# The second attention of a four-layer kernel: another order for the uses of one PSUM bank, on three engines

## The chip, the cores and the metric

The kernel runs on one core of one Trainium2 chip. A time is the device time of one execution in microseconds (us). A NeuronCore has five engines that work side by side and wait for each other by semaphores: TensorE (PE, with its weight loads PEld), VectorE (DVE), ScalarE (ACT), GpSimd (POOL) and SyncE (SP).

## What is computed

Four layers follow each other on x of 16 sequences x 256 tokens x 128 features, all in float32: an attention with 16 heads (a), two local-attention layers with their feed-forward parts (the "ffn" stack), a second attention (b), and the ffn stack again. Each is added to x, after a layer norm. The change touches the second attention alone:

```python
def attn_b(x):                                   # x after a layer norm
    Q, K, V = x @ wq + bq, x @ wk + bk, x @ wv + bv        # 16 heads of 8
    def prep(t):
        h1 = tanh(t @ w1 + b1)                   # 8 -> 128, for each head
        return h1 @ w2 + b2                      # 128 -> 16: real and imaginary part of 8 codes
    qc, kc = complex(prep(Q)), complex(prep(K))
    q1, k1 = qc @ hadamard, kc @ hadamard
    qe, ke = real(R @ q1), real(R @ k1)          # R mixes neighbouring sequences, for each head
    qq, kk = sum(qe ** 2), sum(ke ** 2)
    s = qq[:, :, None, :] * kk[:, None, :, :]
    attn = softmax(s / s)                        # the same weight everywhere, but NaN where s is 0 or not finite
    return (attn @ V) @ wo + bo
```

Since s / s is 1 wherever it is defined, the kernel multiplies the mean of V by a weight that is 1 or NaN, and takes the least and the greatest norm of the keys (the bounds) to find which.

## The kernel before

`build` runs the stages one after the other, each in a block of its own, at whose end all engines meet: `setup`, `attention_a`, `local_stack` "l", `attention_b`, `local_stack` "m". Names of a stage begin with its letter, so b_ps is the PSUM tensor of the second attention.

`attention_b` (L1646) works on 8 groups of 2 sequences, 512 tokens each (`GROUPS`, `NT` = 4 tiles of 128 tokens). For each group:

- `normalise` (VectorE, L1952) writes the normed tokens, `turn` (TensorE, L1690) transposes them into the shared bank, `turned` (ScalarE, L1845) copies them to xT, `sum_tokens` (VectorE, L1970) sums them for V.
- `project(g, kind)` (L1701) multiplies xT by the weights of the keys (kind 0) or the queries (kind 1), again into the shared bank. `high` (ScalarE, L1854) rounds the result to the upper part of a two-part number, `low` (VectorE, L1960) reads the same bank for the rest.
- `hide(n)` (L1735) is 16 matmuls into the six banks 0 to 5, 8 times a group (`SETS`), the first four from the keys, the last four from the queries. ScalarE's `hide(u)` (L1864) takes the tanh of half of them in one instruction, so twice for each n. `encode(n)` (L1749) is 8 matmuls from the tanh into bank 6, read by `codes` (VectorE, L1994) after every second encode.
- `mix_codes(g, kind)` (L1771, eight matmuls), `square` (ScalarE, L1881), `norms` (L1782) and `normed` (ScalarE, L1889) make the norms of one kind, by way of the shared bank twice.
- `key_bounds` (VectorE, L2001 to L2004), `products` (L2013) and `weights` (L2024 to L2035) follow from the norms.
- `sum_values` (L1713), `mean_values` (VectorE, L1976, L1981), `values_out` (L1720) and its copy on ScalarE (L1872) make the mean of V times wo. `attend` (L1792) multiplies it by the weights, `residual` (VectorE, L2043) adds the result to x and then, in the same function, takes the layer-norm statistics of the new x (L417, L420), which only the next stage reads.
- GpSimd makes the mixing matrices (L1929) and adds the bias bo to x (L1933).

The shared bank is bank 7 of b_ps, named `X` in the code. In one group ten matmul steps write it: sum_values, values_out, mix_codes and norms of the queries of the group before, turn and both projections of the next group, mix_codes and norms of the keys of this group, and attend. Each of these has to wait until the one before it has been read by ScalarE or VectorE (or by both). The order on each engine is written out by hand: on TensorE a group is eight slots, each `hide`, then at most two uses of the shared bank, then the `encode` of the slot before. Every engine runs its own list in that order and stops at a semaphore that isn't there yet, with all that is behind it.

Of the kernel before, what the change touches and what calls it, by code (L numbers as in the profile page):

```python
# [1645 lines left out]
def attention_b(nc, w):  # L1646

    with ExitStack() as ctx:
# [5 lines left out]
        GROUPS = QB // NB  # L1654
# [21 lines left out]
        KEYS, QUERIES = 0, 1  # L1676

        with nc.Block() as block:
            @block.tensor
            def _(pe):  # L1680
# [12 lines left out]
                def project(g, kind):  # L1693
# [3 lines left out]
                    if kind == QUERIES:  # L1697
                        pe.wait_ge(s["low"], 2 * g + 1)
                        if g >= 1:
                            pe.wait_ge(s["squared"], 2 * g - 1)  # L1700
# [52 lines left out]
                def mix_codes(g, kind):  # L1753
# [5 lines left out]
                    if kind == KEYS:  # L1759
                        pe.wait_ge(s["low"], min(2 * (g + 1) + 1, 2 * GROUPS))  # L1760
# [14 lines left out]
                def norms(g, kind):  # L1775
# [4 lines left out]
                    if kind == KEYS:  # L1780
                        pe.wait_ge(s["low"], min(2 * (g + 2), 2 * GROUPS))
# [18 lines left out]
                for g in range(GROUPS + 1):  # L1800
# [3 lines left out]
                    encode(n - 1)  # L1804
                    hide(n + 1)
                    values_out(g)
                    encode(n)
                    hide(n + 2)
                    mix_codes(g - 1, QUERIES)
                    encode(n + 1)  # L1810
                    hide(n + 3)
                    norms(g - 1, QUERIES)
                    encode(n + 2)
                    hide(n + 4)
                    turn(g + 1)
                    encode(n + 3)
                    hide(n + 5)
                    project(g + 1, KEYS)
# [3 lines left out]
                    project(g + 1, QUERIES)  # L1822
# [10 lines left out]
            def _(act):  # L1833
# [61 lines left out]
                for g in range(GROUPS):  # L1895
                    u = 2 * SETS * g
                    hide(u)
                    hide(u + 1)
                    hide(u + 2)
                    values_out(g)  # L1900
                    hide(u + 3)
                    hide(u + 4)
                    square(g - 1, QUERIES)
                    hide(u + 5)
                    hide(u + 6)
                    normed(g - 1, QUERIES)
                    hide(u + 7)
                    hide(u + 8)
                    turned(g + 1)
                    hide(u + 9)  # L1910
                    hide(u + 10)
                    high(g + 1, KEYS)
# [4 lines left out]
                    high(g + 1, QUERIES)  # L1917
# [19 lines left out]
            def _(dve):  # L1937
# [99 lines left out]
                def residual(g):  # L2037
# [5 lines left out]
                    nc.vector.tensor_tensor(x, x, ps[:, X, :].rearrange("p (t n) -> p t n", t=NT), ALU.add).then_inc(s["x_out"], 1)  # L2043
                    dve.wait_ge(s["x_out"], g + 1)
# [6 lines left out]
                for g in range(GROUPS + 1):  # L2051
                    n = BLK * g
                    mean_values(g)
                    codes(n - 1)
                    normalise(g + 1)
                    codes(n)
                    products(g - 1)
                    codes(n + 1)
                    low(g + 1, KEYS)
                    sum_tokens(g + 1)  # L2060
                    weights(g - 1)
                    codes(n + 2)
                    low(g + 1, QUERIES)
                    key_bounds(g)
                    residual(g - 1)
        clear(nc, s)
# [50 lines left out]
```

## Time and profile before

| | |
|---|---|
| median of 3 runs | 2470.95 us (2470.70 to 2475.43) |
| the profiled execution | 2461.95 us |
| its span, first to last instruction | 2460.2 us |
| TensorE (PE) busy | 2229.4 us, 91% |
| VectorE (DVE) busy | 1855.6 us, 75% |
| ScalarE (ACT) busy | 1532.3 us, 62% |
| GpSimd (POOL) busy | 1299.8 us, 53% |
| second attention | from 1437 to 1695 us of the span |

A busy share is an average over stages with different limits. What a change within one stage is worth is read from the rows of that stage: which engine has no idle time left there, and by what its remaining idle time is ended. In the rows the matmuls carry modelled ends, and a matmul overlaps its neighbours by a little, so the distance from start to start is the better measure of what a step costs. An idle time is shown in brackets in front of an instruction together with the instruction that ended it.

### The profile page before, as it was taken

How to read it: one execution, taken by the hardware profiler on the slowest of the kernel's cores; microseconds unless marked ns; L12 is line 12 of the kernel's file. 1: busy time of each engine (PE TensorE's matmuls, PEld its weight loads, DVE VectorE, ACT ScalarE, POOL GpSimd, SP SyncE). 2: the span in 40 equal slices, each digit the busy share in tenths (PEclk: the TensorE clock that was granted, in tenths of full speed). 3: DMA queues.
4: the chain of work that ended last, by engine and by line, in shares of the span. 5: the costliest groups of instructions: out<-in, count | busy, mean ns of one | idle time of the engine just before them, and what ended most of it. 6: DMA issues, size and time to landing. Idle time of an engine off the chain costs nothing. (4 is left out here: it accounts for less than half of the span.)

```text
span 2460.2 us, 51505 instructions
## 1 busy us (share of the span) xinstructions
PE 2229.4 (91%) x18412; PEld 1309.9 (53%) x18412; DVE 1855.6 (75%) x4375; ACT 1532.3 (62%) x3710; POOL 1299.8 (53%) x1080
## 2 busy tenths in 40 slices
PE   1999999999979999999999879998899999999996
PEld 1565666656545555655555533333456565655553
DVE  6678777777678888888888625545888888887883
ACT  2566666666646666666666547773666666666663
POOL 0556566566556566665665400001666666666661
PEclk9999999999999999999999989999999999999999
DMA  4000000000000000000000000000000000000000
GB/s 143 1 2 1 1 1 1 2 1 1 1 1 1 2 2 1 2 1 2 2 1 2 1 1 1 1 1 1 1 2 2 1 2 2 1 6 10 6 6 13
DMA packets 14127, 14.16 MB, mean 6 GB/s; under 512 B 3194, under 2 KB 11572, under 8 KB 13876
## 3 DMA queue, kind: packets, MB, share of 16 engines
q1 hardware_dynamic: 13876, 10.87, 1.5%
q8 instruction: 150, 2.46, 0.4%
q14 instruction: 101, 0.83, 0.1%
HBM read 8.77 MB, written 2.10 MB: 4 GB/s over the span
## 5 line engine op out<-in xcount | busy, mean ns | idle before, releaser
L681 ACT ACTIVATE a_ex<-a_sc,a_neg_max 128x256 f32<-128x256 f32 x512 | 255.9, 502 | 129.9 <-DVE a_neg_max L765 129.8
L852 POOL TENSOR_TENSOR a_pr<-a_ex,a_inv 128x512 f32<-128x512 f32 x256 | 260.8, 1039 | 88.4 <-DVE a_inv L776 88.4
L1600 POOL TENSOR_TENSOR l_pr<-l_pr,l_inv 128x512 f32<-128x512 f32 x128 | 132.3, 1040 | 154.4 <-DVE l_inv L1433 154.3
L835 POOL TENSOR_TENSOR a_qk<-a_r 128x512 f32<-128x512 f32 x80 | 102.0, 1275 | 211.7 <-DVE a_r L742 211.7
L1600 POOL TENSOR_TENSOR m_pr<-m_pr,m_inv 128x512 f32<-128x512 f32 x128 | 132.3, 1039 | 147.4 <-DVE m_inv L1433 147.2
L765 DVE CUSTOM_DVE_ANT_0 a_sc<-a_ps,bias_a 128x256 f32<-128x256 f32 x512 | 193.1, 414 | 0.0
L1568 POOL TENSOR_TENSOR m_qk<-m_r 128x1024 f32<-128x1024 f32 x64 | 150.7, 2355 | 64.0 <-PE m_ps L977 40.8
L1568 POOL TENSOR_TENSOR l_qk<-l_r 128x1024 f32<-128x1024 f32 x64 | 150.8, 2355 | 62.6 <-PE l_ps L977 41.2
L1864 ACT ACTIVATE b_hidden<-b_ps,b_b 128x1024 f32<-128x1024 f32 x128 | 141.0, 1111 | 40.6 <-PE b_ps L1735 39.8
L1270 ACT ACTIVATE m_pr<-m_ps,m_neg_max 128x128 f32<-128x128 f32 x512 | 144.1, 377 | 7.9 <-DVE m_neg_max L1424 7.3
L1270 ACT ACTIVATE l_pr<-l_ps,l_neg_max 128x128 f32<-128x128 f32 x512 | 144.1, 377 | 7.9 <-DVE l_neg_max L1424 7.3
L1577 POOL TENSOR_TENSOR m_qk<-m_qk,m_rn 128x1024 f32<-128x1024 f32 x64 | 121.7, 1902 | 49.0 <-ACT m_rn L1233 46.5
L558 PE MATMUL a_ps<-a_kT,a_qT 64*128 64x256 f32 x1024 | 145.2, 402 | 0.1
L1577 POOL TENSOR_TENSOR l_qk<-l_qk,l_rn 128x1024 f32<-128x1024 f32 x64 | 121.7, 1902 | 42.5 <-ACT l_rn L1233 40.0
L570 PE MATMUL a_ps<-ident,a_pr 128*128 128x128 f32 x1024 | 140.1, 280 | 0.2
L570 PEld LDWEIGHTS a_ps<-ident,a_pr 128*128 128x128 f32 x1024 | 109.7, 141 | 43.6 <-issue 37.1
L740 DVE TENSOR_TENSOR a_r<-a_ps,rope_a 128x512 f32<-128x512 f32 (+1 forms) x96 | 57.5, 599 | 94.4 <-PE a_ps L517 89.8
L937 PE MATMUL l_ps<-wqkv_l,l_yT 128*128 128x512 f32 x256 | 123.4, 605 | 4.5 <-DVE l_r L1399 4.5
L937 PE MATMUL m_ps<-wqkv_l,m_yT 128*128 128x512 f32 x256 | 122.0, 599 | 4.5 <-DVE m_r L1399 4.5
L596 PE MATMUL a_ps<-a_pT,a_v 128*64 128x512 f32 x512 | 124.0, 605 | 0.8 <-ACT a_pT L691 0.8
L558 PEld LDWEIGHTS a_ps<-a_kT,a_qT 64*128 64x128 f32 x1024 | 88.1, 186 | 58.2 <-issue 41.4
L1097 PE MATMUL m_ps<-m_hn,w_l 128*128 128x512 f32 (+1 forms) x192 | 102.6, 616 | 6.0 <-DVE m_hn L1457 2.2
(276 smaller groups left out, 5837.2 us busy)
## 6 DMA issues: line engine op xcount, KB each, us to landing
out<-x SPq DMA_DIRECT2D x8, 256.0 KB, 2.3
wqkv_l<-in_L_ffn_wqkv SPq DMA_DIRECT2D x1, 1536.0 KB, 8.3
w_l<-in_L_ffn_w SPq DMA_DIRECT2D x1, 682.0 KB, 9.8
wqkv_a<-in_L_attn_a_Wq SPq DMA_DIRECT2D x1, 512.0 KB, 4.2
wo_l<-in_L_ffn_wo SPq DMA_DIRECT2D x1, 512.0 KB, 9.6
wo_a<-in_L_attn_a_Wo SPq DMA_DIRECT2D x4, 128.0 KB, 2.9
setup_signed<-const_signed_a SPq DMA_DIRECT2D x1, 256.0 KB, 2.7
setup_dist<-const_dist_a SPq DMA_DIRECT2D x1, 256.0 KB, 2.9
```

The lines of the kernel that those rows point to most:

```text
L558: pe.matmul(ps[:, SC + 2 * (i % 2) + e, k * T:(k + 1) * T], qT[rows, t, j, :], kT[rows, b % 2, j // BLK, :], start=True, stop=True).then_i ...
L570: ins = pe.transpose(ps[:, PT + k, (2 * e + c) * P:(2 * e + c + 1) * P], pr[:, (2 * i + k) % 4, e, c * P:(c + 1) * P], w.ident[:])
L596: ins = pe.matmul(ps[64 * e:64 * e + 64, OUT, :], v[:, b % 2, c, 2 * blk + e, :], pT[:, g % 2, e, c].rearrange("p r q -> p (r q)"), start= ...
L681: nc.scalar.activation(ex[:, i % 2, k, e, :], sc[:, i % 2, k, e, :], ACT.Exp, bias=neg_max[:, i % 2, k, e:e + 1], scale=-1.0, accum_out=to ...
L765: nc.vector.tensor_tensor_reduce(out=sc[:, i % 2, k, e, :], in0=ps[:, SC + 2 * (i % 2) + e, k * T:(k + 1) * T], in1=w.bias_a[:, t, slot_he ...
L852: nc.gpsimd.tensor_tensor(pr[:, u % 4], ex[:, i % 2, k], inv[:, i % 2, k, :].unsqueeze(2).broadcast_to((P, 2, T)), ALU.mult).then_inc(s["p ...
L937: ins = pe.matmul(ps[:, QK + c, :], yT[:, seq(j), i * P:(i + 1) * P], w.wqkv_l[:, layer(j), INNER * c:INNER * (c + 1)], start=True, stop=True)
L1270: ins = nc.scalar.activation(pr[:, n % 2, e, c, :], ps[:, SC + e, c * P:(c + 1) * P], ACT.Exp, bias=neg_max[:, n % 2, e, c:c + 1])
L1568: nc.gpsimd.tensor_tensor(qk[:, n % 2, :], r1[:], r2[:], ALU.add).then_inc(s["added"], 1)
L1577: nc.gpsimd.tensor_tensor(by_head, by_head, rn[:, n % 2, :].unsqueeze(2).broadcast_to((P, 2 * HL, DH)), ALU.mult).then_inc(s["qkn"], 1)
L1600: nc.gpsimd.tensor_tensor(pr[:, n % 2, e], pr[:, n % 2, e], inv[:, n % 2, e, :].unsqueeze(2).broadcast_to((P, 4, P)), ALU.mult).then_inc(s ...
L1864: nc.scalar.activation(hidden[:, u % 4], ps[:, b:b + 2, :], ACT.Tanh, bias=w.b1_b[:, 0:1]).then_inc(s["hidden"], 1)
```

## The change

In the attention's matmul order `values_out` moves into the slot of `sum_values`, everything between it and the second projection moves one slot forward, and the second projection gets a slot of its own, one ahead of `mix_codes` of the keys. ScalarE's and VectorE's lists follow. `project(QUERIES)` no longer waits for the squares of the keys of the group before (its bank's last user is now the first projection), `mix_codes(KEYS)` waits for both `low` steps of the next group in place of the first, and `norms(KEYS)` waits for neither. On VectorE `key_bounds` of a group moves from in front of the residual into the next iteration, `weights` moves ahead of `low(KEYS)`, and the layer-norm statistics are a function of their own, which runs an iteration after the residual; that of the last group stands at the end.

```diff
--- before.py
+++ after.py
@@ -1696,8 +1696,6 @@
                     pe.wait_ge(s["xT"], g + 1)
                     if kind == QUERIES:
                         pe.wait_ge(s["low"], 2 * g + 1)
-                        if g >= 1:
-                            pe.wait_ge(s["squared"], 2 * g - 1)
                     pe.matmul(ps[:, X, :], w.wkq_b[:, kind, :], xT[:], start=True, stop=True).then_inc(s["proj"], 1)
 
                 def sum_values(g):
@@ -1757,7 +1755,7 @@
                     pe.wait_ge(s["code"], 2 * k + 2)
                     pe.wait_ge(s["mix"], g + 1)
                     if kind == KEYS:
-                        pe.wait_ge(s["low"], min(2 * (g + 1) + 1, 2 * GROUPS))
+                        pe.wait_ge(s["low"], min(2 * (g + 2), 2 * GROUPS))
                         if g == GROUPS - 1 and g >= 1:
                             pe.wait_ge(s["norms"], 2 * g)
                     else:
@@ -1777,8 +1775,6 @@
                         return
                     k = 2 * g + kind
                     pe.wait_ge(s["squared"], k + 1)
-                    if kind == KEYS:
-                        pe.wait_ge(s["low"], min(2 * (g + 2), 2 * GROUPS))
                     pe.matmul(ps[0:HB, X, :], w.head_of_code[:], squares[:], start=True, stop=True).then_inc(s["norm_ps"], 1)
 
                 def attend(g):
@@ -1802,24 +1798,24 @@
                     hide(n)
                     sum_values(g)
                     encode(n - 1)
+                    values_out(g)
                     hide(n + 1)
-                    values_out(g)
+                    mix_codes(g - 1, QUERIES)
                     encode(n)
                     hide(n + 2)
-                    mix_codes(g - 1, QUERIES)
+                    norms(g - 1, QUERIES)
                     encode(n + 1)
                     hide(n + 3)
-                    norms(g - 1, QUERIES)
+                    turn(g + 1)
                     encode(n + 2)
                     hide(n + 4)
-                    turn(g + 1)
+                    project(g + 1, KEYS)
                     encode(n + 3)
                     hide(n + 5)
-                    project(g + 1, KEYS)
+                    project(g + 1, QUERIES)
                     encode(n + 4)
                     hide(n + 6)
                     mix_codes(g, KEYS)
-                    project(g + 1, QUERIES)
                     encode(n + 5)
                     hide(n + 7)
                     norms(g, KEYS)
@@ -1896,25 +1892,25 @@
                     u = 2 * SETS * g
                     hide(u)
                     hide(u + 1)
+                    values_out(g)
                     hide(u + 2)
-                    values_out(g)
+                    square(g - 1, QUERIES)
                     hide(u + 3)
                     hide(u + 4)
-                    square(g - 1, QUERIES)
+                    normed(g - 1, QUERIES)
                     hide(u + 5)
                     hide(u + 6)
-                    normed(g - 1, QUERIES)
+                    turned(g + 1)
                     hide(u + 7)
                     hide(u + 8)
-                    turned(g + 1)
+                    high(g + 1, KEYS)
                     hide(u + 9)
                     hide(u + 10)
-                    high(g + 1, KEYS)
+                    high(g + 1, QUERIES)
                     hide(u + 11)
                     hide(u + 12)
                     square(g, KEYS)
                     hide(u + 13)
-                    high(g + 1, QUERIES)
                     hide(u + 14)
                     normed(g, KEYS)
                     hide(u + 15)
@@ -2041,6 +2037,10 @@
                     dve.wait_ge(s["xbo"], g + 1)
                     x = w.x[:, NT * g:NT * (g + 1), :]
                     nc.vector.tensor_tensor(x, x, ps[:, X, :].rearrange("p (t n) -> p t n", t=NT), ALU.add).then_inc(s["x_out"], 1)
+
+                def statistics(g):
+                    if not 0 <= g < GROUPS:
+                        return
                     dve.wait_ge(s["x_out"], g + 1)
                     layer_norm_stats(nc, dve, st, w, tiles(g))
 
@@ -2052,17 +2052,19 @@
                     n = BLK * g
                     mean_values(g)
                     codes(n - 1)
+                    key_bounds(g - 1)
                     normalise(g + 1)
+                    statistics(g - 2)
                     codes(n)
                     products(g - 1)
+                    weights(g - 1)
+                    low(g + 1, KEYS)
                     codes(n + 1)
-                    low(g + 1, KEYS)
                     sum_tokens(g + 1)
-                    weights(g - 1)
+                    low(g + 1, QUERIES)
                     codes(n + 2)
-                    low(g + 1, QUERIES)
-                    key_bounds(g)
                     residual(g - 1)
+                statistics(GROUPS - 1)
         clear(nc, s)
```

## Rows read from the trace of the kernel before

**Rows 1.** one steady group by engine: length, busy us, PEclk, DMA share, GB/s

```profile
1565.60:1594.57 28.97, 26.87 (x235) 10.91 (x235) 15.42 (x38) 21.23 (x25) 1.86 (x2) 1.00 0.00 1
```

**Rows 2.** order of time on TensorE, one group: start us, us, engine, line, operation

```profile
1563.46 0.38 PE L1792 MATMUL b_ps<-b_vw,b_wT 16*128 16x128 f32 x2
...
1565.60 0.35 PE L1713 MATMUL b_ps<-b_xsum,wv_b 128*128 128x2 f32 x2 [0.82 <-DVE x L2043]
1565.88 1.06 PE L1749 MATMUL b_ps<-b_hidden,w_b 128*32 128x512 f32 x8
1566.88 1.21 PE L1735 MATMUL b_ps<-b_split,w_b 32*128 32x512 f32 x16
1568.01 0.50 PE L1720 MATMUL b_ps<-wo_b,b_vd 128*16 128x128 f32 x3
...
1569.41 1.20 PE L1735 MATMUL b_ps<-b_split,w_b 32*128 32x512 f32 x16
...
1573.41 1.20 PE L1735 MATMUL b_ps<-b_split,w_b 32*128 32x512 f32 x16
...
1576.36 1.21 PE L1735 MATMUL b_ps<-b_split,w_b 32*128 32x512 f32 x16
...
1579.08 1.20 PE L1735 MATMUL b_ps<-b_split,w_b 32*128 32x512 f32 x16
...
1582.26 1.21 PE L1735 MATMUL b_ps<-b_split,w_b 32*128 32x512 f32 x16
...
1586.14 1.10 PE L1701 MATMUL b_ps<-b_xT,wkq_b 128*128 128x512 f32 x2 [0.80 <-ACT b_squares L1881]
...
1588.16 1.21 PE L1735 MATMUL b_ps<-b_split,w_b 32*128 32x512 f32 x16
```

**Rows 3.** waits of the whole stage: us in total, times, longest

```profile
PE b_ps L1701 <- ACT b_squares L1881: 5.6, 7, 0.8
...
PE b_ps L1713 <- DVE x L2043: 4.9, 6, 0.8
...
PE b_ps L1782 <- DVE b_split L1960: 3.4, 7, 0.5
```

**Rows 4.** order of time on VectorE, the same group

```profile
1562.55 0.67 DVE L2001 TENSOR_REDUCE b_bounds<-b_norm 16x2 f32<-16x512 f32 x1 [1.81 <-ACT b_norm L1889]
...
1564.78 0.67 DVE L2043 TENSOR_TENSOR x<-x,b_ps 128x512 f32<-128x512 f32 x1
...
1566.91 0.37 DVE L1981 TENSOR_SCALAR b_vd<-head_of,b_v_mean 128x16 f32<-128x16 f32 x2
...
1576.25 1.13 DVE L2013 TENSOR_SCALAR b_prod<-b_norm,b_bounds 16x256 f32<-16x256 f32 x4 [1.95 <-ACT b_norm L1889]
...
1583.35 0.67 DVE L2024 TENSOR_SCALAR b_zero<-b_prod 16x1024 f32<-16x1024 f32 x1
...
1586.93 0.41 DVE L2035 TENSOR_SCALAR b_wT<-b_wT 16x512 f32<-16x512 f32 x1
1588.30 0.75 DVE L1994 TENSOR_SCALAR b_code<-b_ps,b_b 128x512 f32<-128x512 f32 x1 [0.96 <-PE b_ps L1749]
1588.97 0.74 DVE L1960 SCALAR_TENSOR_TENSOR b_split<-b_ps,bkq_b,b_split 128x512 fp32r<-128x512 f32 x1
```

**Rows 5.** order of time on ScalarE, the same group: high(QUERIES)

```profile
1587.27 0.69 ACT L1854 ACTIVATE b_split<-b_ps,bkq_b 128x512 fp32r<-128x512 f32 x1 [0.27 <-PE b_ps L1701]
```

**Rows 6.** order of time in the drain of the stage

```profile
1679.09 0.72 DVE L1994 TENSOR_SCALAR b_code<-b_ps,b_b 128x512 f32<-128x512 f32 x1
...
1679.86 3.64 PE L1771 MATMUL b_ps<-b_code,b_mix 128*64 128x512 f32 x8 [2.63 <-DVE b_code L1994]
```

**Rows 7.** one stretch of the drain, columns as in rows 1

```profile
1680.00:1681.00 1.00, 1.00 (x4) 0.37 (x5) 0.00 (x0) 0.00 (x0) 0.00 (x0) 0.50 0.00 0
```

**Rows 8.** order of time on TensorE, first and last group

```profile
1453.12 1.20 PE L1735 MATMUL b_ps<-b_split,w_b 32*128 32x512 f32 x16 [1.28 <-ACT b_hidden L1864]
...
1665.71 1.20 PE L1735 MATMUL b_ps<-b_split,w_b 32*128 32x512 f32 x16 [0.20 <-ACT b_hidden L1864]
```

## The prediction

> **What bounds the kernel now.** I read the shares of the page first, then the second attention alone (it runs from 1437 to 1695 us), then its waits, then one group of it in order of time on each engine. The change touches only this stage, 258 us of the 2460.2 us span. TensorE is the busiest engine of the span in the table above. In one steady group it is busy 26.87 of 28.97 us at the full granted clock, while VectorE has 15.42 us of work and ScalarE 21.23 [rows 1]. So TensorE sets the pace, and 2.10 us a group are its idle time. Three waits hold all of it, always at the same places: `sum_values` for the residual (0.82 us), `project(QUERIES)` for the squares (0.80) [rows 2] and `norms(KEYS)` for the second `low` (3.4 us in 7 cases, 0.48 each). Over the stage they come to 4.9 us in 6 cases, 5.6 in 7 and 3.4 in 7: 13.9 us in 20 cases [rows 3]. A stop also costs the overlap of neighbours: a hide is recorded with 1.21 us, but the next operation starts after 1.13 [rows 2]. With 0.08 us for each of the 20 stops, the three waits are worth 13.9 + 1.6 = 15.5 us.
>
> **The steps on TensorE, start to start** [rows 2]: hide 1.13 (1566.88 to 1568.01), encode 1.00 (1565.88 to 1566.88), sum_values 0.28, values_out 0.40 (1.40 less an encode), mix_codes 1.87 (1569.41 to 1573.41 is 4.00, less hide and encode), norms 0.82 (1573.41 to 1576.36 is 2.95, less the same), turn 0.59 (to 1579.08), project 1.05 (to 1582.26), attend 0.88 (an estimate: what is left of the group). I lay out the new group from 0, the start of its first hide. sum_values starts at 1.13, encode 1.41, values_out 2.41; slot 1: hide 2.81, mix(QUERIES) 3.94; slot 2: hide 6.81, norms 7.94; slot 3: hide 9.76, turn 10.89; slot 4: hide 12.48, project(KEYS) 13.61; slot 5: hide 15.66, project(QUERIES) 16.79; slot 6: hide 18.84, mix(KEYS) 19.97; slot 7: hide 22.84, norms 23.97; attend 25.79. The rest of the working asks for each whether what it waits for is there.
>
> **Residual in front of the bounds.** Now VectorE starts the bounds at 1562.55, and the residual has to follow them, at 1564.78 [rows 4]. attend's last matmuls end at 1563.84 [rows 2]. Without the bounds in front the residual runs from about 1563.9 to 1564.55; TensorE sees its end 0.15 us later (1564.78 + 0.67 = 1565.45 against the start at 1565.60), so at 1564.7. Unstalled, sum_values would start 0.9 us before 1565.60, also at 1564.7. The wait goes, with next to nothing in reserve; I leave 0.1 us for all six groups (0 to 0.5).
>
> **Projections in a row.** project(QUERIES) no longer waits for the squares, but still for low(KEYS), and `weights` is now ahead of this low on VectorE. That is the one new place where something is queued: codes(n), products, weights, low(KEYS). codes(n) starts 0.14 us after the next hide (1588.16 to 1588.30) [rows 2, 4], at 9.90 here, because this slot's encode is the one it needs. It takes 0.67 to the next start, products 1.13, weights 3.99 (1583.35 to 1587.34), low 0.75 [rows 4]: 16.44, seen by TensorE 0.15 later at 16.6. The slot is at 16.79. So the wait goes by 0.2 us. low(QUERIES) follows high(QUERIES): high starts 1.13 after its projection (1586.14 to 1587.27) and takes 0.69 [rows 2, 5], so 16.79 + 1.13 + 0.69 + 0.75 + 0.15 is 19.5 against mix(KEYS) at 19.97: 0.5 us in reserve. There the wait that norms(KEYS) had for this low is absorbed, since a whole slot lies between.
>
> **Bounds, statistics and values_out.** From the start of sum_values it takes 0.35 us of matmul [rows 2], some 0.2 for the mean, 0.37 for vd [rows 4] and 0.15 of transit, 1.1 in all, so vd is there at 2.2 to 2.3 against 2.41: 0.1 to 0.2 in reserve, which exists only because the statistics (1.3 us) and the bounds (2.2 us) stand behind it. Then codes(n-1) from 2.55, bounds to 5.5, normalise to 6.6 (turn wants it at 10.9), statistics to 7.85. codes(n) can't start before 9.90, so 2.05 us lie free: bounds and statistics cost nothing, their cover being hide, mix and norms of slots 1 and 2. The last statistics stay behind the last residual, as now. The moved ScalarE steps follow TensorE's by the same distance as before; ScalarE has 21.23 us of work [rows 1] in what will be some 26.7 us, so it doesn't become the bound. No DMA is moved. POOL's addition to x waits for normalise and the mix, and would come beside the statistics instead of some 5 us behind normalise; POOL's two steps together take 1.86 us a group [rows 1], and nobody waits for them before the next group.
>
> The Trainium skill (SBUF — State Buffer, Who interferes with whom) says that VectorE and GpSimd share a port pair as an exclusive lock and that the loser waits for the whole instruction. By that, normalise and the statistics could lose up to the 1.86 us that POOL's two steps take, and the free 2.05 us would shrink to 0.2; the sum would stand, but rival 1 would be nearer. No row of before shows a VectorE instruction lengthened in this way in this stage.
>
> **The ends of the stage.** In the last group there is nothing to turn or project. A slot with hide and encode alone waits for the tanh: 0.20 us idle, 0.28 with the overlap [rows 8]. There are now three of them in place of two: 0.28 us lost. In the drain, codes(31) starts at 1679.09, behind bounds, residual and statistics, and the mix waits 2.63 us for it, until 1679.86; the encode had ended at 1677.23 [rows 6]. With only the residual ahead, codes(31) starts at about 1677.27: 1.8 us gained; bounds and statistics (3.6 us) then run under mix, squares and norms, which take 6 us until products. After this long idle time the mix took 3.64 us, where another takes 1.87 to the next start, at a granted clock of 0.50, the 1.2 GHz level [rows 6, 7]. With 0.8 us of idle time in place of 2.63 I expect the clock to stay full: another 1.7 us (0 to 1.7). In the first group values_out (0.40) moves into the 1.28 us in which TensorE waits for the first tanh [rows 8]: 0.4 us gained (0 to 2, if the clock, which fell there too, also stays up).
>
> The Trainium skill (TensorE: Matmul & The Clock Gate, Part 1: The HAM clock gate) says of the activity window that "it doesn't reset when your kernel starts". By that the same gap may be caught in one run and missed in another, so that both clock terms can be there or not; without either, the gain is 1.7 us less.
>
> **Sum.** 15.5 - 0.1 - 0.3 + 1.8 + 1.7 + 0.4 = 19.0 us. The profiled execution took 2461.95 us (span 2460.2 and 1.75 around it), so it would take 2442.95. The median of the runs shown is 2470.95, 9.0 us above it; I carry the difference over: 2470.95 - 19.0 = **2452 us**. A group's period should fall from 28.97 to 26.7 us.
>
> **Rivals.** 1: *low(KEYS) is late behind weights.* The reserve is 0.2 us, so half a microsecond on this chain (slower starts, contention with POOL) gives 0.3 to 0.7 us of wait in seven groups, 2 to 5 us: 2454 to 2457. For it: the smallest reserve that the layout has besides the residual's. Against it: the durations are steady to 0.01 us from group to group. 2: *The shared bank trades one wait for another.* values_out (0.1 to 0.2 in reserve), the residual (0) and attend, which waits for the copied norms (0.1), are all tight; if each misses by 0.3 us, that is some 1 us in 7 groups, 7 us, and with the clock not held 1.7 more: 2459 to 2463. This is also the case of a change that does only part of what it says. 3, slower: *VectorE reaches codes(n) late.* Bounds (2.2) and statistics (1.3) now stand ahead of codes(n), products, weights and low. If their cover of 2.05 us and the 0.2 us behind it were gone, for instance because mean_values came 5 us later than laid out, every group would pay beyond 2.25 us of lateness, and from 2.25 + 2.3, 4.6 us, it would pay more than the three waits give back; 6 us late in seven groups cost 26 us against 19 gained: 2478. Against it: in the steady group VectorE has 15.42 us of work in 28.97 [rows 1]. 4: *The clock holds at the start too*, and the profiled gain is 21: 2450.
>
> **How the numbers follow.** Forecast 0.62; rival 1 0.20; rival 2 0.08; rival 3 0.03; rival 4 0.07. About 0.2% (4.9 us) is what a measurement of this kernel can tell from no change. Faster by more than that: 0.62 + 0.20 + 0.07 and 0.06 of rival 2, 0.95. Same: 0.02. Slower: 0.03. The range goes up to 2459, with rival 1 and the edge of rival 2 (12 us gained). Downward rival 4 gives 2450; since one execution of before ran 9 us under the median, the same scatter reaches 2443.
>
> **What would show it.** In the profile after: the three waits gone from TensorE's rows, a period of 26.6 to 26.8 us, the mix of the drain under 2 us and at full clock. Rival 1 shows as idle time before project(QUERIES) ended by b_split on VectorE, rival 2 as idle time before values_out, sum_values or attend, rival 3 as codes(n) starting late with no idle time on VectorE before it. The prediction is wrong if the period stays above 27.5 us, or if another stage changes by more than 2 us.

## The result, and the profile after

The changed kernel took 2443.44 us in the median of four executions (2438.67, 2438.98, 2447.91 and 2448.52), against 2470.83 us before: a ratio of 0.9885, with a 95% interval of 0.9856 to 0.9914. That is 27.4 us less by the medians and 28.4 by the ratio, where 19.0 were forecast. No execution took the median: it lies between 2438.98 and 2447.91. The profiled execution took 2438.67 us with a span of 2436.9, 23.3 us under the one of before.

The steady group is now without idle time on TensorE. The row has the form of [rows 1]: length, then busy time and instructions of PE, PEld, DVE, ACT and POOL, the granted clock, DMA.

```profile
1525.83:1552.60 26.77, 26.77 (x235) 10.93 (x235) 15.87 (x37) 21.08 (x24) 1.90 (x2) 1.00 0.00 1
```

The period fell from 28.97 to 26.77 us, and TensorE is busy for all of it. In order of time, on TensorE of the changed kernel, the places that answer to [rows 2] carry no bracket any more: `sum_values` (now L1711), `values_out` (L1718) and the second projection (L1699, a slot ahead of mix_codes, L1769).

```profile
1525.83 0.38 PE L1711 MATMUL b_ps<-b_xsum,wv_b 128*128 128x2 f32 x2
...
1527.02 0.60 PE L1718 MATMUL b_ps<-wo_b,b_vd 128*16 128x128 f32 x4
...
1541.56 1.12 PE L1699 MATMUL b_ps<-b_xT,wkq_b 128*128 128x512 f32 x2
...
1544.75 1.94 PE L1769 MATMUL b_ps<-b_code,b_mix 128*64 128x512 f32 x8
```

Cut at the same instructions, the two profiled executions compare like this (us; from starts of TensorE's instructions; the forecasts are the terms of the prediction's sum, shared out by stretch):

| stretch | before | after | difference | forecast |
|---|---|---|---|---|
| start of the span to the stage's first matmul | 1437.89 | 1435.15 | -2.7 | 0 |
| first matmul to sum_values of group 0 | 13.59 | 13.48 | -0.1 | 0 |
| sum_values of group 0 to that of group 1 | 27.10 | 23.65 | -3.45 | -1.9 (-3.5 with the clock) |
| six periods, groups 1 to 6 | 173.96 | 160.64 | -13.3 | -13.9 |
| sum_values of group 7 to the next attend | 22.54 | 23.43 | +0.9 | +0.3 |
| attend to the mix of the drain | 4.78 | 3.03 | -1.75 | -1.8 |
| this mix to the first matmul of stage m | 15.40 | 13.70 | -1.70 | -1.7 |
| stage m to the end | 764.94 | 763.82 | -1.1 | 0 |

The second attention gave 19.4 us, 257.37 against 237.93, where the prediction's sum had 19.0. Another 3.9 us came from stages that the change doesn't touch, and the medians lie still further apart than the profiled executions. The prediction had named a change of more than 2 us in another stage as a sign that it was wrong, and the stretch ahead of the stage moved by 2.7. But the kernel before, profiled a second time, began the stage at 1433.20, still earlier than the changed kernel: executions of one kernel differ there by more than these 2 us. So two questions were open: whether the single steps of the sum are right or only add up, and where the rest comes from.

In the last group there is a wait that the prediction had not seen, and the mix of the drain has what [rows 6] had not: the full clock.

```profile
1648.39 1.07 PE L1747 MATMUL b_ps<-b_hidden,w_b 128*32 128x512 f32 x8 [0.67 <-DVE b_code L1990]
...
1659.38 1.94 PE L1769 MATMUL b_ps<-b_code,b_mix 128*64 128x512 f32 x8 [0.87 <-DVE b_code L1990]
```

### The profile page after: what moved, and what is told of

The parts are those of the page before. It is cut to its first block and busy times, and to the rows that moved or that the text cites. A ratio compares the mean times of both kernels' runs of the same rounds, so it can differ in the third digit from the quotient of the medians.

```text
span 2436.9 us, 51497 instructions
## 1 busy us (share of the span) xinstructions
PE 2222.2 (91%) x18412; PEld 1306.2 (54%) x18412; DVE 1858.7 (76%) x4375; ACT 1532.9 (63%) x3710; POOL 1301.5 (53%) x1080
## 5 line engine op out<-in xcount | busy, mean ns | idle before, releaser
L1097 PE MATMUL l_ps<-l_hn,w_l 128*128 128x512 f32 (+1 forms) x192 | 102.6, 617 | 6.0 <-DVE l_hn L1457 2.2
```

The lines of the kernel that those rows point to most:

```text
L1097: pe.matmul(ps[0:k, FF, :], w.w1_l[:, layer(2 * m), lo:lo + k], hn[:], start=True, stop=True).then_inc(s["wide"], 1)
```

## Experiments: the two halves of the change

**VectorE's half alone.** The kernel before, with the statistics as a function of their own and the bounds an iteration later; TensorE and ScalarE keep their lists.

```diff
                     codes(n - 1)
+                    key_bounds(g - 1)
                     normalise(g + 1)
+                    statistics(g - 2)
                     codes(n)
...
                     low(g + 1, QUERIES)
-                    key_bounds(g)
                     residual(g - 1)
+                statistics(GROUPS - 1)
```

> The kernel before with VectorE's part alone: residual in front of the bounds, the bounds at the beginning of the next iteration, the statistics a slot behind. TensorE and ScalarE keep their lists. By the steps of the prediction: the wait of sum_values goes (6 x 0.9 = 5.3 us), the drain gains 1.8 us and 1.7 us by the clock, the waits of project(QUERIES) and norms(KEYS) stay: 5.3 + 3.5 = 8.8 us less in the second attention, period 28.1 us. If instead the residual's wait only made room for another one, the period stays above 28.5 us.

The period is 28.14 us in each of the full groups, and the second attention takes 249.96 us. The kernel before, profiled again beside it, has 29.0 and 258.59, 8.6 us more; against its first profile (257.37) the difference is 7.4. Expected were 8.8. The two profiles of the kernel before differ by stretches at the low clock. Of TensorE's waits for the shared bank two of the three in [rows 3] are left, and the mix of the drain waits 0.9 us:

```profile
PE b_ps L1701 <- ACT b_squares L1881: 5.6, 7, 0.8
PE b_ps L1782 <- DVE b_split L1960: 3.4, 7, 0.5
...
PE b_ps L1771 <- DVE b_code L1994: 0.9, 1, 0.9
```

**The other order alone.** The changed kernel with bounds, residual and statistics where they were.

```diff
                     mean_values(g)
                     codes(n - 1)
-                    key_bounds(g - 1)
                     normalise(g + 1)
-                    statistics(g - 2)
...
                     codes(n + 2)
+                    key_bounds(g)
                     residual(g - 1)
-                statistics(GROUPS - 1)
```

(The statistics are also part of the residual's function again.)

> The changed kernel with bounds, residual and statistics back where the kernel before had them (one after the other at the end of VectorE's iteration); the order of TensorE and ScalarE as changed. By the steps: project(QUERIES) and norms(KEYS) don't wait (7 x 1.45 = 10.1 us less), sum_values waits 0.9 us as before, and values_out, now directly behind the encode, waits some 0.6 us for vd, since the statistics lie in front of the mean values (6 x 0.6 = 3.8 us more); the drain as before. In sum 6 us less in the second attention, period 28.2 us, so that the two halves of the change (8.8 and 6) give less alone than together (19). If the halves were independent, this one would give 10 us.

The period is 28.22 to 28.25 us (28.11 in the first full group), as worked out, and the second attention takes 250.65 us: 6.7 us less than the kernel before in its first profile and 7.9 less than in its second one, somewhat more than the 6 expected. The two waits that the order removes are gone, sum_values still waits, and values_out has the new one:

```profile
1557.35 0.35 PE L1711 MATMUL b_ps<-b_xsum,wv_b 128*128 128x2 f32 x2 [0.85 <-DVE x L2039]
1559.09 0.61 PE L1718 MATMUL b_ps<-wo_b,b_vd 128*16 128x128 f32 x4 [0.39 <-DVE b_vd L1977]
```

So the halves give 7.4 to 8.6 and 6.7 to 7.9 us alone and 19.4 to 20.7 together (237.9 against 257.4 and 258.6). Most of the difference is the wait of values_out, which the new order creates and VectorE's half takes away: the halves shorten the period by 0.86 and 0.76 us alone and by 2.22 together, 0.6 more than their sum in each of six periods.

**Statistics back behind the residual.** The changed kernel with this one part undone (the two calls of `statistics` go as well):

```diff
-                def statistics(g):
-                    if not 0 <= g < GROUPS:
-                        return
                     dve.wait_ge(s["x_out"], g + 1)
                     layer_norm_stats(nc, dve, st, w, tiles(g))
```

> The changed kernel with the statistics back behind the residual, in one function; bounds still behind codes. By the steps of the prediction: sum_values still doesn't wait, but the mean values come 1.3 us later, so that values_out waits 0.6 us (0.7 with the overlap) in six groups: period 27.4 us in place of 26.77, 4 us in all, and the drain is 0.9 us longer. If a whole slot hid them, the period would stay at 26.77 us.

The period is 27.33 us (27.4 expected), the second attention 245.99 us, 8 us more than with the change (4.9 expected, with the drain's 0.9). sum_values has no wait, values_out has it, though a smaller one than laid out:

```profile
1557.59 0.38 PE L1711 MATMUL b_ps<-b_xsum,wv_b 128*128 128x2 f32 x2
...
1559.33 0.61 PE L1718 MATMUL b_ps<-wo_b,b_vd 128*16 128x128 f32 x4 [0.37 <-DVE b_vd L1977]
```

Six waits of 0.56 us are 3.4. Of the rest, 2.4 us lie in the drain (19.1 us from attend to stage m in place of 16.7; the mix waits 1.74 us there and runs at half clock) and 2.2 us in front of the first sum_values, where this execution still had the low clock from the end of stage l; that part has nothing to do with the edit. The expectation had the longer wait of the drain, but not that the clock falls with it.

## Experiments: how much the places on VectorE hold

Rival 1 rested on the 0.2 us before project(QUERIES), rival 3 on the 2.05 us before codes(n). Both reserves can be measured by filling them.

**0.7 us more in weights:**

```diff
                     then(nc.vector.tensor_scalar(zero[:], prod[:], 0.0, 3e38, ALU.is_equal, ALU.mult))
+                    then(nc.vector.tensor_scalar(zero[:], prod[:], 0.0, 3e38, ALU.is_equal, ALU.mult))
```

> The changed kernel with the first instruction of weights (L2020 there, 0.67 us, 0.71 to the next start) done twice, in the chain codes, products, weights, low(KEYS). The prediction gave this chain 0.2 us of reserve before project(QUERIES) waits for low. If that is right, project(QUERIES) waits 0.5 us in each of the seven groups that project (0.6 with the overlap), the period rises from 26.77 to 27.3 us. If the reserve is larger than laid out (0.7 us or more), nothing moves.

The period rose to 27.18 us, and the wait stands where rival 1 had put it:

```profile
1545.06 1.10 PE L1699 MATMUL b_ps<-b_xT,wkq_b 128*128 128x512 f32 x2 [0.39 <-DVE b_split L1956]
```

0.71 us were put in, 0.41 came out in the period: the reserve is 0.3 us, a little more than the 0.2 laid out. This run and the next had one execution each; their periods and rows carry the argument, not their times.

**1.4 us more in the bounds:**

```diff
+                    then(nc.vector.tensor_reduce(bounds[:, g % 2, 0, :], keys, AX.X, ALU.min))
+                    then(nc.vector.tensor_reduce(bounds[:, g % 2, 0, :], keys, AX.X, ALU.min))
                     st.did(nc.vector.tensor_reduce(bounds[:, g % 2, 0, :], keys, AX.X, ALU.min))
```

> The changed kernel with the first instruction of key_bounds three times instead of once, each waited for: 1.3 to 1.4 us more on VectorE, 9 us over the stage, in front of normalise and statistics. The prediction gave this place 2.05 us of reserve behind the wait for the encode. If that is right the period stays at 26.77 us, with 1.4 us more work on VectorE than the other run, which adds 0.7. If VectorE's sum counted and not the place, the period rises by more than in the other run.

The period stayed at 26.77 us in all six groups, with twice as much added as in the run before. Only VectorE's idle time ahead of codes(n) shrank: first the changed kernel, then this one.

```profile
1507.90 0.75 DVE L1990 TENSOR_SCALAR b_code<-b_ps,b_b 128x512 f32<-128x512 f32 x1 [1.80 <-PE b_ps L1747]
```

```profile
1545.97 0.75 DVE L1990 TENSOR_SCALAR b_code<-b_ps,b_b 128x512 f32<-128x512 f32 x1 [0.80 <-PE b_ps L1747]
```

So what counts is the place, not VectorE's sum. The idle time there is 1.8 us (2.05 laid out). The 1.4 us took only 1.0 of it, because normalise became 0.4 us shorter: it took 1.09 us in place of 1.51, and GpSimd's mix, which runs beside it in the changed kernel, was already done (the last section has the rows). The place itself was not filled up: 0.8 us were still free. This execution took 2459.27 us all the same, 20.6 us more than the profiled one of the changed kernel; the next section shows where they lie, which isn't in the six full periods.

## Experiments: where the rest comes from

**Both kernels again, with more executions.**

> The kernel before, once more, to see its own spread. In the profiles the second attention took 19.4 us less after the change (257.37 against 237.93 us from its first matmul to that of the next stage), and 3.9 us came from stages that were not touched. Theory A (clock): the untouched stages differ from execution to execution by stretches at the 1.2 GHz level, so this kernel shows times near 2462 and near 2471 us, the longer ones with a lower mean granted clock (0.985 to 0.989 against 0.992). Theory B (the change moved the later stages too): this kernel shows one time only, 2470.7 +- 1 us, with one mean clock.

> The changed kernel, once more. Theory A (clock): again times near 2438.8 us at a mean granted clock of 0.996 and near 2448.2 us at 0.989, in a share that differs from that of the first runs. Theory B (the change moved the later stages too): the gain over the kernel before is 27 us in every pairing of medians, and the long and short times are not told apart by the clock of stages in front of the second attention.

Theory A held in the main, with a wider spread than its two times. The kernel before ran 41 times in this comparison: from 2458.8 to 2476.2 us, with a median of 2466.5. The 13 fastest had a mean granted clock of 0.991 to 0.993, the seven above 2472 us one of 0.982 or 0.983; a straight line through all 41 gives 1.3 us for each 0.001 of clock and leaves a scatter of 1.5 us. The changed kernel ran ten times in both comparisons together: six times between 2438.5 and 2440.8 us (clock 0.993 to 0.996), four times between 2447.9 and 2451.0 (0.987 to 0.989). Over the 72 executions of the kernel before in all comparisons after the first the median is 2462.5 and the mean 2465.1; the changed kernel's mean is 2443.4. The difference of the means is 21.7 us, with an interval of 18.3 to 24.8 by resampling; with the four of the first comparison it is 22.1. The "2470.95 us" on which the prediction was built were three executions out of the upper half of a wide spread.

The profiles of long executions show where the time goes. Here are stretches of 5 us from the last 36 and 27 us of two profiles, columns as above; first the run with VectorE's half alone (2458.1 us), then the changed kernel (2438.5 us):

```profile
2420.00:2425.00 5.00, 2.84 (x10) 0.73 (x6) 0.42 (x1) 1.47 (x3) 0.73 (x1) 1.00 0.00 0
2425.00:2430.00 5.00, 3.71 (x7) 1.88 (x8) 1.44 (x2) 2.41 (x3) 0.00 (x0) 0.56 0.00 0
2430.00:2435.00 5.00, 3.36 (x5) 0.48 (x3) 0.00 (x0) 1.52 (x3) 0.00 (x0) 0.50 0.16 52
...
2450.00:2455.00 5.00, 1.50 (x5) 0.72 (x4) 1.53 (x3) 0.00 (x0) 0.00 (x0) 0.50 0.15 49
```

```profile
2410.00:2415.00 5.00, 2.25 (x4) 0.59 (x4) 0.59 (x2) 2.27 (x4) 0.73 (x1) 1.00 0.00 0
2415.00:2420.00 5.00, 3.23 (x10) 1.32 (x10) 1.10 (x2) 2.30 (x3) 0.00 (x0) 1.00 0.17 52
...
2430.00:2435.00 5.00, 1.89 (x10) 1.16 (x8) 1.53 (x3) 0.00 (x0) 0.00 (x0) 0.96 0.08 26
```

It is the drain of the last stage, in which TensorE waits 0.5, 0.7 and 2.2 us and then 0.8 to 1.0 us ahead of nearly every matmul. In the one the clock falls to the 1.2 GHz level near the wait of 2.2 us and stays there to the end, in the other it holds until the last 2 us. From the first matmul of stage m to the end the profiles have 773.2 us (VectorE's half), 773.2 (the other order) and 772.8 (longer bounds) where the clock fell there and stayed low, and 763.8 to 767.7 in the other six: some 9 us for this one event. In two of those six (statistics back, 765.2, and longer weights, 767.7) it fell at the same wait too, but came back within some 3.5 us. These are the first step behind the wait in the run with longer weights, and one of the same size two steps later:

```profile
2421.96 2.07 PE L1097 MATMUL m_ps<-m_hn,w_l 128*128 128x512 f32 x2 [2.23 <-DVE m_hn L1457]
...
2424.90 1.10 PE L1097 MATMUL m_ps<-m_hn,w_l 128*128 128x512 f32 x2
```

So what costs 9 us is not the fall, but that the clock stays low. Stage l has the same drain. In the run with the longer bounds the clock fell and stayed low in both, and the second attention began at 1442.59 us in place of 1435.1; the two rows are the drains of stage l and of stage m in that one execution:

```profile
1412.00:1446.00 34.00, 23.47 (x36) 9.53 (x37) 9.67 (x30) 5.98 (x9) 2.23 (x3) 0.51 0.00 0
2426.00:2457.00 31.00, 20.07 (x32) 8.03 (x32) 6.06 (x10) 5.23 (x6) 0.00 (x0) 0.51 0.06 17
```

Together these are 16 of its 20.6 us. The other 4.2 lie in the attention all the same, but nearly all before the six periods: 1.9 ahead of the first sum_values and 2.0 in the first group, which has no bounds to take, while the clock was low from 1453.5 to 1464.

The Trainium skill (TensorE: Matmul & The Clock Gate, Part 1: The HAM clock gate) calls the number of slow matmuls at a start run-variable, since the activity window runs freely; the profiles agree for these drains: the same instructions with the same waits hold the clock in one execution and lose it in the next.

**Filling the wait.** Two matmuls of the kind that the kernel keeps its clock with, ahead of the wait of 2.2 us, in the kernel before and in the changed one:

```diff
                     turn_queries(job(t - 1, 1), 0)
+                    if t == LAST + 1:
+                        keep_clock(pe, w, ps[:, QK, :], 2)
                     widen(t - 2, 1, 0)
```

> The kernel before, with two more matmuls of the kind that keeps the clock (about 1.9 us) in the drain of both local stacks, in front of the widening matmul that TensorE waits 2.2 us for. So far 41 executions of the kernel before lie between 2458.8 and 2476.2 us with mean clocks from 0.993 down to 0.982, and in two profiles of longer executions the clock is at 1.2 GHz for 33 us, from this wait of the last stage to the end, and the time from the first matmul of that stage is 773.1 us in place of 764. Theory A (the long executions are those in which this wait lets the clock fall): the executions above 2465 us go, all lie within 2456 to 2464 us. Theory B (the clock's fall has no single place): the spread and the median of 2466.5 us stay.

> The changed kernel with the same two matmuls. Theory A: no more executions above 2445 us (4 of 10 so far lie between 2447.9 and 2451.0), all within 2436 to 2442 us, and the median is 20 us (19 to 22) below that of the kernel before with the same addition: that is what the second attention gives. Theory B: the two groups of times stay.

Half of this came true. The kernel before with the addition ran 12 times between 2454.7 and 2465.2 us, median 2459.6; of the 20 executions of the kernel before beside it, six were above 2465.2, up to 2476.5. The changed kernel with it ran six times between 2438.4 and 2445.0 us. So the longest executions are gone, but the spread did not shrink to what Theory A asked for: the profile of the changed kernel shows that the clock still fell, only later in the drain (the same six matmuls of L1110 take 1.56 us at full clock).

```profile
2424.66 1.12 PE L1097 MATMUL m_ps<-m_hn,w_l 128*128 128x512 f32 x2 [0.84 <-DVE m_gT L1471]
2426.64 1.56 PE L1097 MATMUL m_ps<-m_hn,w_l 128*85 128x512 f32 x2 [0.84 <-DVE m_gT L1471]
2429.03 2.93 PE L1110 MATMUL m_ps<-m_gT,w_l 128*128 128x256 f32 x6 [0.84 <-DVE m_gT L1471]
```

The difference of the medians of this pair is 17.1 us and that of their means 17.9 (15.7 to 20.2), below the 19 to 22 expected, with the 19.4 of the profiles inside the interval.

**The same, and two repairs in the second attention:** codes of the last full group ahead of weights, and more matmuls that keep the clock in its drain.

```diff
-                        keep_clock(pe, w, ps[:, 0, :], 4)
+                        keep_clock(pe, w, ps[:, 0, :], 6)
                     attend(g - 1)
-                keep_clock(pe, w, ps[:, 0, :], 1)
+                keep_clock(pe, w, ps[:, 0, :], 3)
...
                     products(g - 1)
+                    if g == GROUPS - 1:
+                        codes(n + 1)
                     weights(g - 1)
                     low(g + 1, KEYS)
-                    codes(n + 1)
+                    if g < GROUPS - 1:
+                        codes(n + 1)
```

> The changed kernel with these two matmuls, with codes of the last full group in front of weights (where nothing is projected any more, so that the encode doesn't wait 0.67 us for it), and with 6 and 3 matmuls in place of 4 and 1 that keep the clock in the drain of the second attention. 0.7 us less there by the order of codes; the last stage begins at full clock in place of 6.8 us at 1.2 GHz: 1.5 us less (0 to 3). Some 2436 us in all, 2.2 us below the changed kernel's shortest times. If the matmuls don't keep the clock, only the 0.7 us remain.

The median was 2440.74 us (2439.2 to 2442.5): the expected 2436 were missed. The order of codes did its part: from sum_values of group 7 to attend it took 22.96 us in place of 23.42, for the wait of 0.67 became one of 0.20 for the tanh. Stage m began at full clock. But from attend to its first matmul it took 4.85 us in place of 4.16, since the third matmul outlasted VectorE's statistics, and in the profile the drain of stage l still lost its clock.

**All waits of the drains filled.** Two full matmuls in the wait of 2.2 us, one of half the width in each wait of 0.8 us behind it, in both local stacks; 2 in place of 3 after the attention's last attend.

```diff
+                def fill(t):
+                    if t == LAST + 1:
+                        keep_clock(pe, w, ps[:, QK, 0:256], 1)
...
+                    fill(t)
                     widen(t - 2, 1, 2)
...
+                    fill(t)
                     widen(t - 2, 0, 0)
```

(The same line stands ahead of the other two widen(t - 2, 0, ...), of both narrow steps and, an iteration later, of turn_back; keep_clock takes the width of its bank.)

> The changed kernel with codes of the last full group in front of weights, 6 and 2 matmuls that keep the clock in the drain of the second attention, and in the drain of both local stacks two of them in the 2.2 us wait and one of half the width (256 columns, 0.45 us) in each of the waits of 0.8 us behind it. If the low clock at the end comes from the idle time of this drain, wherever it is caught, the executions now lie within 2434 to 2440 us and none is above 2442; the mean clock is 0.995 or more in all. If the matmuls themselves are in the way, the shortest time is above 2440 us.

It came true. Six executions between 2435.2 and 2437.4 us, median 2436.47, mean clocks of 0.997 to 0.999, against 2461.73 us for the kernel before beside it (2456.5 to 2472.5): a ratio of 0.9887 (0.9864 to 0.9909). It beats the kernel before by 25.3 us. All six lie below the ten of the changed kernel: the shortest by 3.3 us, the longest by 13.6, the medians by 4 to 7. But the changed kernel wasn't run again beside it. Measured against the kernel before of its own comparison, the changed kernel had gained 25.9 us in the medians and 22.9 in the means, this one 25.3 and 27.8, with intervals that overlap. What is clear is the spread: 2.2 us, where the changed kernel had 12.5 and the kernel before beside it 16. On TensorE the filling matmuls (L411) leave the waits behind them at 0.4 us and delay nothing that can be seen: the distance between the starts of two widening matmuls was 1.98 us in the row before (2424.66 to 2426.64) and is 1.97 here.

```profile
2420.66 1.12 PE L1097 MATMUL m_ps<-m_hn,w_l 128*128 128x512 f32 x2 [0.41 <-DVE m_gT L1482]
2421.62 0.59 PE L411 MATMUL m_ps<-wqkv_l,ident 128*128 128x256 f32 x2
2422.63 1.09 PE L1097 MATMUL m_ps<-m_hn,w_l 128*85 128x512 f32 x2 [0.41 <-DVE m_gT L1482]
```

## Why the prediction was right, and where it was not

**The sum of the stage** stood: 19.0 forecast, 19.4 in the profiles, with a period of 26.77 where 26.7 was laid out. That it came so near is partly luck: the first group gave 1.6 us more than its term, the six periods and the last group 0.6 us less each.

- *Residual in front of the bounds*: right. VectorE's half alone took exactly this wait away, 0.86 us in each period (29.0 to 28.14) where 0.9 was put, and the prediction's "next to nothing in reserve" sufficed.
- *Projections in a row*: right. The reserve of 0.2 us ahead of project(QUERIES) measures 0.3, and 0.7 us more on that chain turn into 0.4 us of wait, so rival 1 was a real danger, kept out by a third of a microsecond.
- *values_out*: the prediction said that its 0.1 to 0.2 us of reserve exist only because statistics and bounds stand behind it. Right, and it is why the halves of the change give more together than alone. With the statistics back in front, vd ended 1.69 us after the start of sum_values in place of 1.04 (0.65 later) and the period rose by 0.56, so the reserve is about 0.1 us. The 1.3 us that the expectation had counted were partly hidden, since the mean has to wait for sum_values anyway. (Of rival 2, which rested on such reserves, the terms come to 7 + 1.7 us, so to 2461 and not to 2463.)
- *The free time ahead of codes(n)*: 2.05 us laid out, 1.8 us measured. The loss is of the kind that the prediction had drawn from the Trainium skill's rule (SBUF — State Buffer, Who interferes with whom): normalise takes 1.51 us in the changed kernel, where POOL's mix starts within it, and 1.09 in the run with the statistics back, where the mix started only at its end. That is 0.4 us, less than the 1.86 that the prediction had as the bound, and the statistics, which it had counted in, were not lengthened.
- *The ends*: the drain was right in both terms, 1.75 for 1.8 and 1.70 for 1.7. The last group was not: +0.9 for +0.3. The prediction costed only the third slot without bank work, and checked the queue behind weights for low, not for codes(n + 1), which stands behind it too. In a full group the slots are long enough; in the last one they are shorter and the encode waits 0.67 us. It went away when codes was put first.
- *The first group*: 3.45 us less, inside the range given (0.4 to 2 beside the 1.5 of the two waits), since the clock held where it had fallen (in the kernel before it was low from 1454.5 to 1458). This is what rival 4 had. It isn't a property of the change alone: in the run with longer bounds, which has the new order too, the clock fell in this group and the same stretch took 25.65 us in place of 23.65.

**The step that failed is the carrying over**: "the median of the runs shown is 2470.95, 9.0 us above it; I carry the difference over." The 9.0 us were put on top as if they belonged to the kernel. They are a difference between executions: later the kernel before took anything from 2456 to 2476 us, and the changed kernel's own executions fell half into a short class (2438.7 and 2439.0) and half into a long one (2447.9 and 2448.5). Three profiles show what makes an execution some 9 us longer, the clock that stays low through the drain of the untouched last stage. That the three timed executions of before were of this kind isn't shown, since their clocks aren't on record; in the 41 later ones times like theirs, 2470.4 us and more, had a mean clock of 0.984 or less. A difference between classes of executions isn't a constant that can be added. Over all executions the means lie 21.7 us apart (18.3 to 24.8), which holds the 19.0; the rest of the 27.4 between the first medians is, as far as these runs show, which executions fell into two samples of four. Its time by the profiled execution was forecast as 2442.95 and came out as 2438.67, 4.3 us less, 3.9 of them from the untouched stages, where the first profile of before had lost more clock than the one after: at the end of stage l it was low from 1427.5 to 1441, in the changed kernel from 1434.5 to 1438. The range was made the same way: it reached down to 2443 by the scatter of four executions, where 72 executions spread over 20 us. For the same reason the 0.2% that the prediction took as measurable was too fine: the intervals of the comparisons with the changed kernel are 0.25 to 0.3% to either side.

What stays open: whether the change itself alters how often the clock falls in the last drain (4 of 10 executions of the changed kernel were long; 32 of 72 of the kernel before took over 2465 us). Nothing here shows that it does. And 5 of 5 profiles in which the mix of the drain waited 1.7 us or more had it at half clock, and all eight in which it waited 0.9 had it at full clock, so that term of 1.7 us was a safe one, unlike the last stage's.

## What to carry to other kernels

Lay the shared resource's uses out slot by slot, with the time at which each waits and the time at which its reader is done. Here that gave a period to 0.1 us, and it says which reserves are thin; fill a reserve with a doubled instruction to measure it, and read the wait that comes out of it. Check every step behind a moved block of work, in the shorter last iteration too. And look at the granted clock of every execution before medians are compared: if it varies, forecast the difference and not the median, and keep TensorE busy through the drains first: here that took the spread of the executions from 12 us to 2, which makes small changes measurable.

## What the runs showed of the hardware

Five profiles lost the clock at the wait of 2.2 us in the last drain. In three of them it did not come back before the end, some 30 us later (granted clock 0.51 in the row above), although TensorE went on working between its waits; in the other two it came back within some 3.5 us and fell again later, 12 us ahead of the end or in the last 2. With the filling matmuls in these waits it held in the profile until the last microsecond, and the mean clock of the whole kernel was 0.997 to 0.999 in all six executions. Some 30 us at the 1.2 GHz level are 0.6% of the mean clock (an estimate: half of 30 us out of 2436), so that none of the six can have lost a whole drain.

The conflict between VectorE and GpSimd could be seen and measured. POOL's mix started 0.57 us after normalise in the changed kernel, and normalise took 1.51 us in place of 1.09 to 1.11, while POOL's 0.61 us did not grow. Of the four instructions the third alone was longer, 0.74 us in place of 0.33; it ended 0.07 us after POOL's mix. In contrast, the statistics beside POOL's addition were not lengthened (0.85 us beside, 0.87 without). First VectorE and POOL of the changed kernel, then VectorE with the statistics back:

```profile
1503.39 1.51 DVE L1948 TENSOR_SCALAR b_xn<-x,mean_var,rstd 128x128 f32<-128x128 f32 x4
1504.83 0.85 DVE L417 BATCH_NORM_STATS2 stats<-x 128x6 f32<-128x128 f32 x4
```

```profile
1503.96 0.61 POOL L1925 TENSOR_TENSOR b_mix<-code_rows,mix_b 128x256 f32<-128x256 f32 x1 [24.46 <-PE b_ps L1769]
1504.98 1.29 POOL L1929 TENSOR_TENSOR x<-x,bo_b 128x512 f32<-128x512 f32 x1 [0.41 <-DVE b_xn L1948]
```

```profile
1557.48 0.87 DVE L417 BATCH_NORM_STATS2 stats<-x 128x6 f32<-128x128 f32 x4
...
1562.08 1.09 DVE L1948 TENSOR_SCALAR b_xn<-x,mean_var,rstd 128x128 f32<-128x128 f32 x4
```

That fits the lock on a shared port pair of the Trainium skill (SBUF — State Buffer, Who interferes with whom): one of the four instructions of normalise waited for POOL's to end, 0.4 us. It cost the kernel nothing since it fell into a place with 1.8 us to spare.
